# Squares transposed and reduced on VectorE, value parts read in place, bands scaled on ScalarE

**Profiler page.** How to read it: one execution, slowest core, us unless ns; L and a number is a source line. 1 busy time by engine, 2 the same in 40 slices (tenths; PEclk the granted TensorE clock), 3 DMA queues, 4 the chain that set the end, 5 groups by cost and what they waited for, 6 DMA issues and landing times.

```text
span 4747.4 us, 141619 instructions
## 1 busy us (share of the span) xinstructions
PE 4436.3 (93%) x51792; PEld 4259.2 (90%) x51792; DVE 3599.6 (76%) x7894; ACT 3326.7 (70%) x8843; POOL 3219.1 (68%) x3519
## 2 busy tenths in 40 slices
PE   2888999999999999999999999999999999999992
PEld 2788999999999999999999999999999999999982
DVE  5766778887887878887788878887788777777763
ACT  5766677777777777777777767777777776666652
POOL 2555666676777777777777767777777777777762
PEclk8999999999999999999999999999999999999996
DMA  5544455586877778777777767777678776666668
GB/s 182 126 100 110 113 121 129 136 189 165 186 189 186 181 169 189 184 189 178 174 189 181 190 164 182 190 186 187 162 187 191 186 167 145 155 150 156 155 153 261
DMA packets 1823073, 798.83 MB, mean 168 GB/s; under 512 B 1629216, under 2 KB 1629616, under 8 KB 1822384
## 3 DMA queue, kind: packets, MB, share of 16 engines
q1 hardware_dynamic: 1822384, 789.77, 68.7%
HBM read 395.15 MB, written 260.05 MB: 138 GB/s over the span
## 4 chain that ended last, share of the span: by engine, by line
PE 70%; POOL 13%; issue 6%; POOLq 4%; ACT 3%; DMA 2%; SPq 1%; DVE 1%; ACTq 0%; DVEq 0%
PE bank L1136 48%; PE bank L1302 8%; PE bank L1244 6%; PE bank L1289 4%; POOL xl L722 3%; PE bank L1275 3%; POOL vals L729 2%; POOL dl L736 2%; POOL vpart L676 2%; POOL fin L682 2%; DMA out<-fin 1%; DMA chunk<-x 1%; ACT xh L874 1%; ACT ysq L865 1%; POOLq L579 0%
## 5 line engine op out<-in xcount | busy, mean ns | idle before, releaser
L722 POOL TENSOR_TENSOR xl<-xr,xh 128x512 fp32r<-128x512 f32 x512 | 654.7, 1279 | 584.4 <-ACT xh L874 569.9
L729 POOL TENSOR_TENSOR vals<-vals,vpart 128x528 f32<-128x528 f32 x512 | 614.8, 1201 | 519.2 <-ACT vpart L915 519.1
L1036 DVE TENSOR_TENSOR gath<-bank,mv 128x512 f32<-128x512 f32 x503 | 347.9, 692 | 622.9 <-PE bank L1244 622.0
L1021 DVE TENSOR_REDUCE rank<-bank 128x8 f32<-128x512 f32 x1024 | 694.8, 690 | 94.4 <-PE bank L1136 81.5
L849 ACT ACTIVATE yh<-bank,bpf 128x256 fp32r<-128x256 f32 x1024 | 428.4, 469 | 364.6 <-PE bank L1136 363.7
L1136 PE MATMUL bank<-xh,wph 128*128 128x256 f32 x2048 | 583.8, 285 | 92.7 <-POOL xl L722 58.8
L1046 DVE TENSOR_TENSOR hot<-bank,rank 128x512 bf16<-128x512 f32 x1024 | 655.6, 682 | 0.0
L676 POOL TENSOR_TENSOR vpart<-vals,vpart 128x528 bf16<-128x528 f32 x512 | 611.6, 1194 | 64.6 <-ACT vpart L843 64.5
L736 POOL TENSOR_TENSOR dl<-dsq,dh 128x512 fp32r<-128x512 f32 x503 | 649.6, 1291 | 6.6 <-ACT dsq L917 6.4
L889 ACT ACTIVATE dh<-bank 128x512 fp32r<-128x512 f32 x503 | 299.8, 596 | 481.8 <-PE bank L1275 481.5
L1136 PE MATMUL bank<-ch,yh 128*128 128x256 f32 x2048 | 620.9, 303 | 0.0
(11 more groups left out here) (204 smaller groups left out, 13241.6 us busy)
## 6 DMA issues: line engine op xcount, KB each, us to landing
xr<-x SPq DMA_DIRECT2D x1024, 128.0 KB, 2.5
mixed<-xr SPq DMA_DIRECT2D x480, 256.0 KB, 2.6
chunk<-x SPq DMA_DIRECT2D x448, 256.0 KB, 3.9
fin<-mixed SPq DMA_DIRECT2D x448, 256.0 KB, 3.8
out<-fin SPq DMA_DIRECT2D x896, 128.0 KB, 3.4
xr<-x SPq DMA_DIRECT2D x64, 256.0 KB, 6.6
hot_t<-hot SPq DMA_TRANSPOSE x1024, 2.5
out<-hot_t SPq DMA_DIRECT2D x18, 512.0 KB, 6.0
```

The costliest lines, as they stand in the source:

```text
L722: pool.tensor_tensor(xl[:, G0 % 2], xr[:, G0 % SLOTS], xh[:, G0 % 2].bitcast(F32), ALU.subtract).then_inc(s_xl, 1)
L729: pool.tensor_tensor(vals[:, G2 % 2], vals[:, G2 % 2], vpart[:, 0], ALU.subtract).then_inc(s_r1, 1)
L1021: op = V.tensor_reduce(rank[:, t], sims[t], axis=AX.X, op=ALU.max)
L1036: V.tensor_tensor(g_out.rearrange("p (a c) -> p a c", c=CH) if J1 >= late and J1 % 2 else gath[:, :].rearrange("p (a c) -> p a c", c=CH), ...
```

**Timings so far.**

| | before |
|---|---|
| median of 3 runs | 4761.88 us (4758.69 to 4763.6) |
| the profiled execution's span | 4747.4 us |
| TensorE matmuls busy | 4436.3 us, 93% |
| VectorE busy | 3599.6 us, 76% |
| ScalarE busy | 3326.7 us, 70% |
| GpSimd busy | 3219.1 us, 68% |
| DMA engines busy, mean | 68.7% (main queue) |
| one step, from the first transpose of `gath` at 2601.80 us to that of the next at 2610.17 us | 8.37 us |
| VectorE's reduction of a 128x512 bank (`rank`), mean of one | 690 ns |
| GpSimd's scaling of a band (`fin`, 128x512), mean of one | 774 ns |
| ScalarE's casts of `vals` to `vpart` (128x528), mean of one | 643 and 634 ns |

**Computes.**

```python
y = einsum('nchw,dc->ndhw', x, Wp) + bp                 # 512 channels: 8 heads of 32 point + 32 value channels
# per image, head and quadrant (64 x 64 pixels): 64 centres = means of 8 x 8 blocks of y
nx = x_point / maximum(norm(x_point), 1e-12)            # per pixel and head
nc = c_point / maximum(norm(c_point), 1e-12)
sim = sigmoid(alpha * einsum('mlc,msc->mls', nx, nc) + beta)
max_v, max_i = sim.max(axis=2), sim.argmax(axis=2)
agg = cat([c_value, 1]).at[max_i].add(max_v * cat([x_value, 1]))   # 33 channels a head
agg = agg[:, :-1] / agg[:, -1:]
out = x + einsum('nchw,dc->ndhw', max_v * agg[max_i], Wm) + bm
```

**Patch.** The norms: `ysq` is transposed on TensorE into bank 0 (fp32, 128 columns each), and VectorE sums 32 columns at a time, then guards. The value parts: `vals` has five buffers of fp32 in place of two, and the matmul reads the upper 16 bits of each word (`vtop`) as its bf16 part; the two remainders are subtracted by GpSimd. ScalarE's two casts to bf16 are gone. The scaling of finished bands moves from GpSimd to ScalarE, between `yh` and `ysq`. To make room, `CHUNKS` goes from 4 to 3 and `SIGS` from 24 to 20, `identb` is dropped, `zero` is read by broadcast, and one buffer of the last image's bands lies elsewhere and is loaded later.

```diff
-CHUNKS = 4
+CHUNKS = 3
-SIGS = 24
+SIGS = 20
...
-        vals = sb("vals", [P, 2, TILES, HEADS, CH + 1])
-        vpart = sb("vpart", [P, 3, TILES, HEADS, CH + 1], BF16)
+        vals = sb("vals", [P, 5, TILES, HEADS, CH + 1])
+        vtop = vals[:, :, :, :, :].rearrange("p q t h c -> p q t (h c)").bitcast(BF16).rearrange(
+            "p q t (h c e) -> p q t h c e", h=HEADS, e=2)[:, :, :, :, :, 1]
+        REST2 = 2
...
+        def whole(G):
+            return 0 if G % 2 == 0 else 4
+        def rest1(G):
+            return 1 if G % 2 == 0 else 3
...
@@ block.gpsimd
                 if on(G3):
-                    pool.wait_ge(s_v2, upto(G3))
-                    pool.tensor_tensor(vpart[:, 2], vals[:, G3 % 2], vpart[:, 1], ALU.subtract).then_inc(s_v3, 1)
-                for n, b in scale_at(i):
-                    u = n * BANDS + b
-                    pool.wait_ge(s_ab, upto(n))
-                    pool.wait_ge(s_fin[u % 2], upto(u // 2, 32))
-                    for k in range(K):
-                        op = pool.tensor_scalar(fin[:, u % 2, :, k], fin[:, u % 2, :, k], scale[n % 2][:, k:k + 1],
-                                                offset[n % 2][:, k:k + 1], ALU.mult, ALU.add)
-                    op.then_inc(s_scaled, 1)
+                    pool.wait_ge(s_r1, upto(G3))
+                    pool.wait_ge(s_agg, upto(G3 - 1))
+                    pool.tensor_tensor(vals[:, REST2], vals[:, rest1(G3)], vtop[:, rest1(G3)],
+                                       ALU.subtract).then_inc(s_v3, 1)
...
                 if on(G2):
-                    pool.wait_ge(s_v1, upto(G2))
-                    pool.tensor_tensor(vals[:, G2 % 2], vals[:, G2 % 2], vpart[:, 0], ALU.subtract).then_inc(s_r1, 1)
+                    pool.wait_ge(s_vs, upto(G2))
+                    pool.wait_ge(s_vm, upto(G2))
+                    pool.wait_ge(s_agg, upto(G2 - 2))
+                    pool.tensor_tensor(vals[:, rest1(G2)], vals[:, whole(G2)], vtop[:, whole(G2)],
+                                       ALU.subtract).then_inc(s_r1, 1)
@@ block.scalar
-                if on(G3):
-                    act.wait_ge(s_r1, upto(G3))
-                    nc.scalar.activation(vpart[:, 1], vals[:, G3 % 2], ACT.Copy).then_inc(s_v2, 1)
...
+                for n, band in scale_at(i):
+                    u = n * BANDS + band
+                    act.wait_ge(s_ab, upto(n))
+                    act.wait_ge(s_fin[u % 2], upto(u // 2, 32))
+                    for k in range(K):
+                        op = nc.scalar.activation(fin[:, u % 2, :, k], fin[:, u % 2, :, k], ACT.Identity,
+                                                  scale=scale[n % 2][:, k:k + 1], bias=offset[n % 2][:, k:k + 1])
+                    op.then_inc(s_scaled, 1)
                 if on(G1):
                     act.wait_ge(s_n2, upto(G1 - 1))
...
-                if on(G2):
-                    act.wait_ge(s_vs, upto(G2))
-                    act.wait_ge(s_agg, upto(G2 - 1))
-                    act.drain()
-                    nc.scalar.activation(vpart[:, 0], vals[:, G2 % 2], ACT.Copy).then_inc(s_v1, 1)
@@ block.vector
                 if on(G1):
                     dve.wait_ge(s_n2, upto(G1))
-                    V.tensor_scalar(rnorm[:, :], n_ps[:, 0:TILES * HEADS], NORM2_MIN, None, ALU.max).then_inc(s_nc, 1)
+                    V.tensor_reduce(norm2[:, :], n_ps[:, :].rearrange("p (a c) -> p a c", c=CH), axis=AX.X,
+                                    op=ALU.add).then_inc(s_n2s, 1)
+                    dve.wait_ge(s_n2s, upto(G1))
+                    V.tensor_scalar(rnorm[:, :], norm2[:, :], NORM2_MIN, None, ALU.max).then_inc(s_nc, 1)
@@ block.tensor
                                 op = mm(a_ps[64 * j:64 * j + 64, kt].rearrange("p (q c) -> p q c", q=PARTS),
-                                        hot[:, G3 % 2, t, h * CENTRES:(h + 1) * CENTRES], vpart[:, :, t, h, :],
+                                        hot[:, G3 % 2, t, h * CENTRES:(h + 1) * CENTRES],
+                                        vtop[:, 2 * (G3 % 2):2 * (G3 % 2) + PARTS, t, h, :],
                                         start=False, stop=False, skip_group_check=True)
...
                     for t in range(TILES):
                         for m in range(M):
-                            c = HEADS * t + HPM * m
-                            op = mm(n_ps[:, c:c + HPM], ysq[:, m, t * P:(t + 1) * P], hsum[:, :, 0], start=True,
-                                    stop=True)
+                            c = (t * M + m) * P
+                            op = nc.tensor.transpose(n_ps[:, c:c + P], ysq[:, m, t * P:(t + 1) * P], ident[:, :])
                     op.then_inc(s_n2, 1)
```

More of the change, by code:

```diff
@@ L123, in cluster_block @@
         mv = sb("mv", [P, SIGS, TILES, HEADS])
-        vals = sb("vals", [P, 2, TILES, HEADS, CH + 1])
-        vpart = sb("vpart", [P, 3, TILES, HEADS, CH + 1], BF16)
+        vals = sb("vals", [P, 5, TILES, HEADS, CH + 1])
+        vtop = vals[:, :, :, :, :].rearrange("p q t h c -> p q t (h c)").bitcast(BF16).rearrange(
+            "p q t (h c e) -> p q t h c e", h=HEADS, e=2)[:, :, :, :, :, 1]
+        REST2 = 2
         rank = sb("rank", [P, TILES, HEADS])
+        norm2 = sb("norm2", [P, TILES * HEADS])
         rnorm = sb("rnorm", [P, TILES * HEADS])
@@ L130, in cluster_block @@
         ez = sb("ez", [P, 2, TILES * HEADS])
-        zero = sb("zero", [P, KT * AGG], BF16)
+        zero = sb("zero", [P, 1, P], BF16)
         gath = sb("gath", [P, TILES * HEADS * CH])
@@ L173, in cluster_block @@
         ident = sb("ident", [P, P])
-        identb = sb("identb", [P, P], BF16)
         gsum = sb("gsum", [P, P])
@@ L229, in cluster_block @@
         s_n2 = sem("norms")
+        s_n2s = sem("norms_summed")
         s_nc = sem("norms_guarded")
@@ L235, in cluster_block @@
         s_te = sems("transposed", 4)
-        s_v1 = sem("values_part1")
+        s_vm = sem("values_weight")
         s_r1 = sem("values_rest1")
-        s_v2 = sem("values_part2")
-        s_v3 = sem("values_part3")
+        s_v3 = sem("values_rest2")
         s_agg = sem("aggregated")
@@ L300, in cluster_block @@
         hold = [hot_t[:, 2 * h:2 * h + 2].rearrange("p a k f -> p (a k f)").bitcast(F32) for h in range(HOTS // 2)]
-        hold += [chunk[:, 2 * h:2 * h + 2].rearrange("p a f -> p (a f)") for h in range(2)]
+        hold += [chunk[:, 0:2].rearrange("p a f -> p (a f)")]
+        hold += [hot[:, :, :, :].rearrange("p b t f -> p (b t f)").bitcast(F32)]
         hold += [w[:, :, :].rearrange("p k f -> p (k f)") for w in (wraw, ws)]
@@ L313, in held_at @@
             found = [h for h in range(HOTS // 2) if i == max(last_in(2 * h), last_in(2 * h + 1)) + GATHER + 1]
-            for h, at in ((9, NG - 6), (10, NG - 6), (11, NG - 4), (12, NG - 2), (13, NG - 1)):
+            for h, at in ((9, NG - 6), (10, NG + 4), (11, NG - 4), (12, NG - 2), (13, NG - 1)):
                 if i == at:
@@ L413, in hold_band @@
                     sp.wait_ge(s_g, upto(max(last_in(2 * h), last_in(2 * h + 1))))
-                elif h < 11:
+                elif h == 9:
                     sp.wait_ge(s_squared, upto(N * UNITS - 1))
+                elif h == 10:
+                    sp.wait_ge(s_agg, upto(NG - 1))
+                    for G in (NG - 2, NG - 1):
+                        sp.wait_ge(s_te[G % 4], upto(G // 4, 16 * TILES))
                 elif h == 11:
@@ L479, in _ @@
             pool.memset(ident[:, :], 0.0)
-            pool.memset(identb[:, :], 0.0)
             pool.memset(gsum[:, :], 1.0 / 8)
@@ L484, in _ @@
             pool.affine_select(out=ident[:, :], in_=ident[:, :], compare_op=ALU.not_equal, fill=1.0, base=0,
-                               pattern=[[-1, P]], channel_multiplier=1)
-            pool.affine_select(out=identb[:, :], in_=identb[:, :], compare_op=ALU.not_equal, fill=1.0, base=0,
                                pattern=[[-1, P]], channel_multiplier=1)
@@ L839, in _ @@
             for i in range(STEPS):
-                G0, G1, G2, G3, J1, J3 = i, i - 1, i - 2, i - 3, i - GATHER, lagged(i, ADD)
-                if on(G3):
-                    act.wait_ge(s_r1, upto(G3))
-                    nc.scalar.activation(vpart[:, 1], vals[:, G3 % 2], ACT.Copy).then_inc(s_v2, 1)
+                G0, G1, G2, J1, J3 = i, i - 1, i - 2, i - GATHER, lagged(i, ADD)
                 if on(G1):
@@ L876, in _ @@
                     act.wait_ge(s_mv, upto(G2))
-                    act.wait_ge(s_v3, upto(G2 - 2))
-                    nc.scalar.activation(vals[:, G2 % 2, :, :, CH:CH + 1].rearrange("p t h o -> p (t h) o"),
-                                         mv[:, G2 % SIGS].rearrange("p t (h o) -> p (t h) o", o=1), ACT.Copy)
+                    act.wait_ge(s_agg, upto(G2 - 2))
+                    nc.scalar.activation(vals[:, whole(G2), :, :, CH:CH + 1].rearrange("p t h o -> p (t h) o"),
+                                         mv[:, G2 % SIGS].rearrange("p t (h o) -> p (t h) o", o=1), ACT.Copy
```

(12 more changed lines are left out.)

**Outcome.** New time over old: 1.1482, so slower.

The changed kernel takes 5461.89 us in the median (5458.09 to 5465.57), the kernel before 4760.28 us beside it: a ratio of 1.1482, 95% interval 1.1466 to 1.1499. It is slower by 702 us, outside the predicted range.

A forecast was written before the change was run, and what follows sets the result against it. TensorE was taken to bound the kernel; 225 us saved less 150 us given back made 75 us gained (20 with the gap), so 4700 us, range 4600 to 4810; faster 0.62, within 0.2% 0.10, slower 0.28.

The forecast's parts named there:

- TensorE's 93%: Whole loop: TensorE bounds the kernel, busy 93% of the span; an unstalled step lasts 8.37 us, all matmuls, 512 times.
- VectorE's and ScalarE's longer rows: VectorE gets a 0.69 us reduction a step before the guard; ScalarE two activations of about 0.63 us in 224 steps.
- The prediction's way to the slow side: Scaling steps take 9.1 us through a late band or busier VectorE, plus the gap: about 4850 us; slower had chance 0.28.
- reduction, guard and handovers: After the row statistics on VectorE, these take 0.95 us, putting the next projection at 13.9.
- The saving on TensorE: Four transposes replace eight short matmuls summing squares: 0.44 us a step, 225 us over 512 steps; with the gap 128 us.
- a gap of 0.17 us: Possible TensorE idle time behind the four transposes, before the next weight load; cuts the saving to 0.25 us a step.
- The scaling between `yh` and `ysq`: On ScalarE it delays ysq and VectorE's yl; 224 steps give back 0.67 us, 150 us (with the gap 0.48 us, 108 us).
- the sum: TensorE's saving less what the scaling steps give back: 75 us gained, or 20 with the gap.

**Why the prediction was wrong.**

The main cause of the slowdown is the fourth buffer of `chunk`, the next image's input, that the change gave up to make room. Taken from the kernel before by itself, it costs 559 us (4752.4 to 5311.0 us); given back to the changed kernel, it returns 619 of the 702 us (5461.9 to 4843.2 us).

**The step that failed: the change's list of costs left out the buffers.** The prediction went from TensorE's 93% to the matmuls saved and VectorE's and ScalarE's longer rows, and put nothing, without a reason, for going from four chunk buffers to three. It was the largest term. The page of before could have told, in its line of these loads (KB each, median us from issue to landing):

```profile
chunk<-x SPq DMA_DIRECT2D x448, 256.0 KB, 3.9
```

The loads landed 3.9 us after issue, and the program issues them in SyncE's queue behind the step's transposes, loads of `x`, store of `mixed` and load of a band, in a step of about 8 us; one buffer fewer moves the issue by one chunk, into the step of use wherever a step pools two. That made 103 waits, 543 us in all. VectorE passes most of them on to TensorE through the guard that stands behind the pooling: with the fourth buffer back, VectorE's waits for chunks fell by 504 us and TensorE's waits for the guard by 444 us. The prediction's way to the slow side did name a late load, but of a band in `fin`, at 0.98 us a step, and ended at 4850 us.

**A second cost was not seen: the guard's operand moved from PSUM to SBUF.** The prediction took 0.95 us for reduction, guard and handovers, which leaves the guard its length of before, 0.17 us. From SBUF it took 0.60 us in the median and up to 1.19 us, because it did not end before the GpSimd instruction that was running did. With four chunk buffers in place, letting it read PSUM again gave 147 us (4843.2 to 4696.5 us). The Trainium skill's page "SBUF — State Buffer", section "Who interferes with whom", has the rule: a `tensor_scalar` whose operands meet certain conditions can enter a mode in which VectorE needs the port pair that it shares with GpSimd, and whoever comes second waits for the first. The 301 long guards of this trace, which end 27 to 36 ns after the GpSimd instruction that ran, agree with it, and so does the steady 0.17 us from PSUM; which mode the guard ran in no run shows.

**The terms that were priced came close, in part by luck.** The saving on TensorE was put at 0.44 us a step, 225 us, or at 0.25 us if a gap of 0.17 us followed the transposes. A step free of other waits went from 8.37 to 7.93 us, and no gap came; the kernel with four chunk buffers, the guard on PSUM and the scaling on GpSimd takes 4567.8 us, 185 us less than before. How much of this the transposes bring and how much the value parts read in place, no run shows apart. The scaling between `yh` and `ysq` was put at 0.67 us in each of 224 steps, 150 us. Moving it back to GpSimd gave 129 us, 0.58 us a step, though the long step shown was 0.98 us longer than its neighbours (8.90 against 7.92 us) and ScalarE's two activations take 1.51 us rather than 1.26; why the average is less than the step shown, no run shows. With the buffers and the guard as before and the scaling on ScalarE, the kernel takes 4696.5 us, 56 us less than before, where the sum gave 75 us and the forecast was 4700 us for the whole: a saving 40 us too large and a cost 21 us too large partly cancel.

**What the clock adds.** In steps with such a wait, matmuls behind it are slower as well. From the kernel after, the chain of waits (start us, length us, what; the projection is L1149, the gather L1257) and the granted clock of the same stretches, as a share of full speed (PEclk):

```profile
2067.01 1.62 PE bank L1149 x12
2068.63 0.73 PE bank L1257 x24
...
2074.75 4.55 DMA chunk<-x
...
2081.62 2.90 PE bank L1149 x12
2084.52 1.32 PE bank L1257 x24
```

```profile
core 0: us, PE busy (x) PEld busy (x) DVE busy (x) ACT busy (x) POOL busy (x), PEclk, DMA share, GB/s
...
2067.00:2069.30 2.30, 2.29 (x37) 2.26 (x38) 1.83 (x4) 1.03 (x4) 2.14 (x2) 1.00 0.97 236
2081.00:2086.00 5.00, 4.38 (x37) 4.31 (x38) 2.53 (x7) 1.86 (x7) 0.00 (x0) 0.50 0.01 3
```

After 6.31 us without a matmul the clock of the next stretch was granted at 0.50, the lower of its two levels (1.2 GHz), and projection and gather took 4.22 us in place of 2.35. Over the whole run the granted clock fell from 0.980 to 0.933 and came back to 0.980 with the fourth buffer. An estimate from these rows is 1.9 us behind a wait like this one; over the 94 waits that the fourth buffer removed that would be up to 180 us, while the measured rest, beyond the 504 us of the waits themselves, is 115 us. That this rest is the clock's is not shown by a run of its own.

**What to carry to other kernels.**

Price what a change gives up for its memory as carefully as what it computes: find the fullest step that a prefetched buffer feeds, and count in the queue's order whether its load, one buffer later, is still issued a step ahead. An instruction on VectorE that now reads and writes SBUF where it read PSUM can be held up by GpSimd, and this shows in the spread of its durations, not among the waits. A change with several parts can hide a good one: here the same transposes and value parts that stand in a kernel 15% slower make one 3.9% faster once the buffer, the guard and the scaling are put right.

**What the runs showed of the hardware that was not expected.**

- A `tensor_scalar` of 128x16 fp32 between SBUF tensors took 0.17 to 1.19 us beside a busy GpSimd between 1000 and 4000 us, and 0.17 us always with its source in PSUM. The long ones ended 27 to 36 ns after the GpSimd instruction that ran when they began.
- Four fp32 transposes of 128x128 hold TensorE for 0.39 us; eight fp32 matmuls with four columns, on the same data, 0.88 us.
- ScalarE's scaling of a 128x512 half of a band with scale and offset by channel takes 0.80 us, and GpSimd's 0.77 us; ScalarE's plain copy of the same size takes 0.63 us.
